# Graph attention: blocks of two halves with 64 nodes each, and products for pairs of tiles

### What is the reference?

```python
q = (x @ Wq + bq).reshape(n, 8, 16); k, v likewise
scores = sum(q[dst] * k[src], axis=-1) * 16**-0.5 + (edge_features @ We + be)
e = exp(scores - segment_max(scores, dst)[dst])
probs = e / (segment_sum(e, dst) + 1e-10)[dst]
agg = segment_sum(probs[:, :, None] * v[src], dst)
out = layernorm(x + agg @ Wo + bo)
```

### Which lines change?

A block has two halves of 14 tiles each (57 blocks, the last three of 26, 16 and 10 tiles; 1564 tiles instead of 1563). Each half has a window of its own of 64 nodes: half 0 lies in partitions 0 to 63, half 1 in 64 to 127. The 0/1 matrices have 64 columns per tile instead of 128. One product spreads the queries of a pair of tiles, one of each half, and one product sums a pair; of its result only the two diagonal quarters are used, and a further small product folds the sum that crosses from half 0 to half 1. A slot sequence has 7 slots for a block instead of 8; the run maxima go by half, and the sequence of run ends across the partitions has 512 entries instead of 256. Node inputs, codes and outputs are moved by half, two DMAs where there was one.

```diff
-    full = max(2 * QUAD, (P - 7) * E // (N * P))
+    pairs = -(-E // (2 * P))
+    full = max(QUAD, (P // 2 - 7) * E // (N * P))
...
+    W, NH, SEQ = P // 2, 2 * len(TILES), 4 * P
...
-    SLOT = 8
+    SLOT = 7
...
             def build_onehot(q):
...
-                for t in range(t0, t1):
-                    column = FIRST_TILE[b] + t
-                    one = act.activation(distance[:, q % 2, (t - t0) * P:(t - t0 + 1) * P], iota_n[:, :],
+                for u in range(t0, t1):
+                    column = FIRST_TILE[b] + u % 2 * HALF[b] + u // 2
+                    one = act.activation(distance[:, q % 2, (u - t0) * W:(u - t0 + 1) * W], iota_n[:, 0:W],
                                          ACT.Abs, bias=neg_rel[:, column:column + 1])
...
-                act.activation(onehot[:, q % 2, 0:(t1 - t0) * P], distance[:, q % 2, 0:(t1 - t0) * P], ACT.Relu,
+                act.activation(onehot[:, q % 2, 0:(t1 - t0) * W], distance[:, q % 2, 0:(t1 - t0) * W], ACT.Relu,
                                bias=1.0, scale=-1.0).then_inc(s_onehot, 1)
...
-                dve.tensor_tensor_scan(seq_f[:, :], seq_far[:, 0:2 * P + 1], seq_val[:, :], FAR, ALU.add, ALU.max
+                dve.tensor_tensor_scan(seq_f[:, :], seq_far[:, 0:SEQ + 1], seq_val[:, :], FAR, ALU.add, ALU.max
                                        ).then_inc(s_seqf, 1)
...
-                dve.tensor_copy(sums_sb[:, b % 2, :], sums(b)).then_inc(s_sums, 1)
+                for j in range(2):
+                    one = dve.tensor_copy(sums_sb[j * W:(j + 1) * W, b % 2, :], half_sums(b, j))
+                one.then_inc(s_halves, 1)
+
+            def add_folded(b):
+                dve.wait_ge(s_folded, b + 1)
+                dve.tensor_tensor(sums_sb[W:W + 1, b % 2, :], folded(b), sums_sb[W:W + 1, b % 2, :], ALU.add
+                                  ).then_inc(s_sums, 1)
...
-                pe.matmul(ps_t[:, 0:(t1 - t0) * P], node_code[:, :], codes[:, b % CBUF, t0 * P:t1 * P],
+                pe.matmul(ps_t[:, 0:(t1 - t0) * W], node_code[:, :], codes[:, b % CBUF, t0 * W:t1 * W],
                           start=True, stop=True).then_inc(s_bynode, 1)
...
-                for t in range(t0, t1):
-                    one = pe.matmul(ps_q[q % 2][:, (t - t0) * D:(t - t0 + 1) * D],
-                                    onehot_t[:, q % 2, (t - t0) * P:(t - t0 + 1) * P], q_blk[:, b % QBUF, :],
-                                    start=True, stop=True)
+                for k in range((t1 - t0) // 2):
+                    one = pe.matmul(ps_q[q % 2][:, k * 2 * D:(k + 1) * 2 * D], onehot_t[:, q % 2, k * P:(k + 1) * P],
+                                    q_blk[:, b % QBUF, :], start=True, stop=True)
                 one.then_inc(s_byedge, 1)
...
-                for t in range(t0, t1):
-                    one = pe.matmul(sums(b), onehot[:, q % 2, (t - t0) * P:(t - t0 + 1) * P], wv[:, q % 2, t - t0, :],
-                                    start=(t == 0), stop=False)
+
+                for k in range((t1 - t0) // 2):
+                    one = pe.matmul(sums(b), onehot[:, q % 2, k * P:(k + 1) * P],
+                                    wv[:, q % 2, 2 * k:2 * k + 2, :].rearrange("p j w -> p (j w)"),
+                                    start=(t0 + k == 0), stop=False)
                 one.then_inc(s_summed, 1)
...
+            def fold_halves(b):
+
+                pe.wait_ge(s_halves, b + 1)
+                pe.matmul(folded(b), carry_from[0:W, 2 * b + 1:2 * b + 2], sums_sb[0:W, b % 2, :], start=True, stop=True
+                          ).then_inc(s_folded, 1)
...
-                    if at_node(v, 7) is not None:
-                        normalise(at_node(v, 7))
+                    if at_node(v, 8) is not None:
+                        normalise(at_node(v, 8))
```

More of the change, by code:

```diff
@@ L25, in numbered, with tiles_of_halves @@
     return {name: i + 1 for i, name in enumerate(names)}
-def tiles_of_blocks(N, E):
-    tiles = -(-E // P)
-    full = max(2 * QUAD, (P - 7) * E // (N * P))
[L32 to L36, removed]
+def tiles_of_halves(N, E):
+    pairs = -(-E // (2 * P))
+    full = max(QUAD, (P // 2 - 7) * E // (N * P))
+    if pairs <= 4 * full:
+        return [min(full, pairs - t) for t in range(0, pairs, full)]
+    whole = -(-pairs // full) - 2
+    rest = pairs - whole * full
     return [full] * whole + [rest - rest // 2, rest // 2 - rest // 5, rest // 5]
@@ L44, in graph_attention @@
     HD = D // H
-    TILES = tiles_of_blocks(N, E)
+    HALF = tiles_of_halves(N, E)
+    TILES = [2 * half for half in HALF]
     NB, T, NT = len(TILES), TILES[0], sum(TILES)
+    W, NH, SEQ = P // 2, 2 * len(TILES), 4 * P
     FIRST_TILE = [sum(TILES[:b]) for b in range(NB + 1)]
-    SLOT = 8
+    SLOT = 7
     LAG = 5
@@ L63, in graph_attention @@
     WV = D + H
-    ROWS, ROW = dst_row.shape[0], T * P // 2
-    CODE, KNOWN = 5, 3
-    assert 2 * NB <= ROWS <= P and T % 2 == 0
+    ROWS, ROW = dst_row.shape[0], HALF[0] * P
+    CODE, KNOWN = 8, 3
+    assert NH <= ROWS <= P
     STAGES = 6
@@ L152, in graph_attention @@
         y_out = sb("y_out", [P, 2, D])
-        first_row = sb("first_row", [1, NB + 1], I32)
+        first_row = sb("first_row", [1, NH + 1], I32)
         general_i = sb("general_i", [1, 1], I32)
[L155 to L159, removed]
+        ends_i = sb("ends_i", [1, 2 * NH], I32)
+        base_f = sb("base_f", [1, NH + 1])
+        step_f = sb("step_f", [1, NH])
+        last_f = sb("last_f", [1, NH])
+        over = sb("over", [1, 2 * NH])
         found = sb("found", [1, 4])
@@ L182, in graph_attention @@
         part_i = run_max[:, 0:1].bitcast(I32)
-        node_col, node_sq, falls = run_max[:, 2:2 + CODE], run_max[:, 8:9], run_max[:, 9:10]
+        node_col, node_n, node_sq, falls = run_max[:, 2:2 + CODE], run_max[:, 10:11], run_max[:, 11:12], run_max[:, 12:13]
         g_kv = in_kv(GP, 1, 0, KV)
@@ L209, in graph_attention, with half_sums, folded @@
         banks = (ps_q[0], ps_q[1], ps_t, ps_w)
[L210 to L216, removed]
+        turned_ends = ps_s[0:H, 0:SEQ]
+        back_max = ps_s[:, 0:4 * H]
+        turned_drop = ps_s[0:1, 4 * H:5 * H]
+        new_q = ps_s[:, P:P + D]
+        base_ps = ps_e[:, KV:KV + NH]
+        step_ps = ps_e[:, KV + NH:KV + 2 * NH]
+        falls_ps = ps_e[0:1, KV + 2 * NH:KV + 2 * NH + 1]
         code_ps = ps_s[0:CODE, 0:P]
-        assert 2 * NB + KV + 1 <= 512 and EPAIRS * P <= EGROUPS * 512
+        assert 2 * NH + KV + 1 <= 512 and EPAIRS * P <= EGROUPS * 512
         def sums(b):
-            return ps_a[b % 2][:, 0:WV]
+            return ps_a[b % 2][:, 0:2 * WV]
+        def half_sums(b, j):
+            return ps_a[b % 2][j * W:(j + 1) * W, j * WV:(j + 1) * WV]
+        def folded(b):
+            return ps_a[b % 2][W:W + 1, 2 * WV:3 * WV]
         def turned(b):
@@ L250, in graph_attention @@
         s_nodecode = sem("s_nodecode")
-        NODECODE = numbered("squares", "high", "columns", "rows")
+        NODECODE = numbered("numbers", "squares", "high", "columns", "rows")
         s_const = sem("s_const")
@@ L310, in in_seq, with by_half @@
         def in_seq(a):
-            return a[:, 1:2 * P + 1].rearrange("h (p e) -> h e p", e=2)
+            return a[:, 1:SEQ + 1].rearrange("h (j p e) -> h j e p", j=2, e=2)
+        def by_half(a, n):
+            return [by_head(a, n).rearrange("p h (s j) -> p j h s", j=2)[:, j] for j in range(2)]
         def columns(b, t0, t1):
@@ L371, in load_codes @@
                     sync.wait_ge(s_bynode, FIRST[b - CBUF + 1])
-                n = TILES[b] * P
-                sync.dma_start(codes[0:KNOWN, b % CBUF, 0:n], code_table[:, b * T * P:b * T * P + n]
-                               ).then_inc(s_code[b % CBUF], 16)
+                n = HALF[b] * P
+                for j in range(2):
+                    row = 2 * b + j
+                    sync.dma_start(codes[j * KNOWN:(j + 1) * KNOWN, b % CBUF, 0:n], code_table[:, row * ROW:row * ROW + n]
+                                   ).then_inc(s_code[b % CBUF], 16)
             def load_edges(b):
@@ L554, in exponentials @@
                     act.wait_ge(s_carried, b - 1)
-                act.activation(ps_w[:, 0:n], run_fwd[:, 0:n], ACT.Exp)
-                act.activation(weight[:, b % 2, 0:n], run_fwd[:, 0:n], ACT.Exp)
+                t = HALF[b]
+                for j in range(2):
+                    shifted = by_head(run_fwd, 2 * t)[:, :, j * t:(j + 1) * t]
+                    act.activation(by_half(ps_w, 2 * t)[j], shifted, ACT.Exp)
+                    act.activation(by_half(weight[:, b % 2, :], 2 * t)[j], shifted, ACT.Exp)
                 act.activation(keep[:, :], turned_drop, ACT.Exp).then_inc(s_weights, 1)
@@ L599, in _ @@
                         copy_q(chain(v, 6) + QBUF)
[L600 to L601 removed]
                     if at_node(v, 4) is not None:
[L603 removed]
+                        copy_turned(at_node(v, 4))
+                    if at_node(v, 5) is not None:
```

(94 more changed lines are left out.)

182 lines of the change are left out of this document (95 added, 87 removed).

### What did one profiled run look like?

How to read it: one execution, slowest core, us unless ns; L and a number is a source line. 1 busy time by engine, 2 the same in 40 slices (tenths; PEclk the granted TensorE clock), 3 DMA queues, 4 the chain that set the end, 5 groups by cost and what they waited for, 6 DMA issues and landing times.

```text
span 2068.0 us, 30062 instructions
## 1 busy us (share of the span) xinstructions
PE 1471.3 (71%) x8396; PEld 1171.8 (57%) x8499; DVE 1296.7 (63%) x3263; ACT 1106.3 (53%) x3304; POOL 1514.5 (73%) x1577
## 2 busy tenths in 40 slices
PE   5677777677677776776766777767767767687676
PEld 4455565565565555655655556556556555565564
DVE  5356666666666666566666666666666666666675
ACT  0145555555565555555555555555555556555564
POOL 5777777777777777777777777777777777777760
PEclk8678879888788798897888887888888888878786
DMA  8544444444444444444444445444444444444430
GB/s 290 173 128 129 129 152 129 129 151 129 137 143 129 152 129 128 152 129 135 146 129 149 131 129 152 128 130 151 129 146 134 129 152 129 129 152 129 143 114 13
DMA packets 104337, 285.11 MB, mean 138 GB/s; under 512 B 28940, under 2 KB 43821, under 8 KB 97644
## 3 DMA queue, kind: packets, MB, share of 16 engines
q0 software_dynamic: 75024, 204.97, 34.0%
q1 hardware_dynamic: 26436, 71.54, 10.2%
q10 hardware_dynamic: 2712, 6.67, 0.9%
HBM read 271.83 MB, written 11.23 MB: 137 GB/s over the span
## 4 chain that ended last, share of the span: by engine, by line
POOL 70%; issue 23%; PE 3%; DMA 1%; DVE 1%; ACT 1%; ACTq 0%; POOLq 0%; DVEq 0%
POOL kv_buf L460 70%; PE ps_a L1108 1%; DMA kv_buf<-kv_table,src_i 1%; PE ps_q L1038 1%; DMA kv_table<-kv_buf 1%; DVE wv L747 1%; ACT distance L525 0%; PE ps_t L1038 0%; PE ps_w L1038 0%; DMA bias_row<-in_L_gnn_bv 0%; ACT onehot L531 0%; PE ps_q L1073 0%; PE ps_a L1154 0%; PE ps_a L1155 0%; DVE seq_f L821 0%
## 5 line engine op out<-in xcount | busy, mean ns | idle before, releaser
L460 POOL DMA_INDIRECT kv_buf<-kv_table,src_i x1563 | 1491.1, 954 | 494.3 <-issue 467.9
L1108 PE MATMUL ps_a<-wv,onehot 128*128 128x136 f32 x3126 | 541.3, 323 | 321.4 <-ACT onehot L531 311.9
L1108 PEld LDWEIGHTS ps_a<-wv,onehot 128*128 128x128 f32 x3126 | 490.2, 225 | 395.5 <-ACT onehot L531 374.3
L727 DVE TENSOR_TENSOR prod<-ps_q,kv_buf 128x512 f32<-128x512 f32 (+1 forms) x418 | 274.1, 656 | 686.4 <-issue 369.1
L516 ACT ACTIVATE onehot_t<-ps_t 128x512 f32<-128x512 f32 (+1 forms) x418 | 235.7, 564 | 626.9 <-PE ps_t L1062 607.9
L1073 PE MATMUL ps_q<-q_blk,onehot_t 128*128 128x128 f32 x3126 | 503.1, 311 | 81.5 <-DVE prod L727 73.2
L1073 PEld LDWEIGHTS ps_q<-q_blk,onehot_t 128*128 128x128 f32 x3126 | 456.8, 223 | 101.0 <-issue 95.9
L525 ACT ACTIVATE distance<-iota_n,neg_rel 128x128 f32<-128x128 f32 x1563 | 502.1, 394 | 0.0
L747 DVE TENSOR_TENSOR wv<-kv_buf,ps_w 128x512 f32<-128x512 f32 (+1 forms) x418 | 266.9, 639 | 9.3 <-PE ps_a L1108 7.8
L737 DVE TENSOR_REDUCE score<-prod 128x32 f32<-128x512 f32 (+1 forms) x418 | 268.8, 643 | 5.5
L531 ACT ACTIVATE onehot<-distance 128x512 f32<-128x512 f32 (+1 forms) x418 | 251.6, 602 | 13.2
(11 more groups left out here) (138 smaller groups left out, 1241.5 us busy)
## 6 DMA issues: line engine op xcount, KB each, us to landing
edge_f<-in_edge_blk SPq DMA_DIRECT2D x51, 1024.0 KB, 5.5
kv_buf<-kv_table,src_i POOLq DMA_INDIRECT x1563, 2.8
kv_table<-kv_buf ACTq DMA_DIRECT2D x12, 512.0 KB, 4.7
xt_blk<-in_x_t SPq DMA_DIRECT2D x54, 64.0 KB, 2.2
out<-y_out SPq DMA_DIRECT2D x54, 64.0 KB
kv_buf<-in_x_perm SPq DMA_DIRECT2D x5, 512.0 KB, 8.8
code_table<-kv_buf SPq DMA_DIRECT2D x1, 1260.0 KB, 8.4
codes<-code_table SPq DMA_DIRECT2D x51, 22.5 KB
```

The source lines that it names most:

```text
L460: pool.indirect_dma_start(kv_buf[:, b % NBUF, t, :], None, kv_table, bass.IndirectOffsetOnAxis(ap=src_i[:, column:column + 1], axis=0)).th ...
L727: dve.tensor_tensor(prod[:, q % 2, 0:n * D].rearrange("p (t d) -> p t d", d=D), ps_q[q % 2][:, 0:n * D].rearrange("p (t d) -> p t d", d=D) ...
L1108: one = pe.matmul(sums(b), onehot[:, q % 2, (t - t0) * P:(t - t0 + 1) * P], wv[:, q % 2, t - t0, :], start=(t == 0), stop=False)
```

### What were the times without the change?

| what | us |
|---|---|
| median of 3 runs (2066.59 to 2069.88) | 2067.83 |
| the profiled execution | 2069.89 |
| its span in the profile | 2068.0 |
| GpSimd busy | 1514.5 |
| TensorE busy, matmul | 1471.3 |
| TensorE busy, weight load (overlaps) | 1171.8 |
| VectorE busy | 1296.7 |
| ScalarE busy | 1106.3 |

### What did the forecast say?

The prediction took GpSimd's gathers, 1.25 us a tile, to bound the kernel: 2067.8 us before, + 1.3 for one more gather, - 4 for a shorter end, = 2065 us, with 2054 to 2077 to hold it 8 times in 10.

### Faster or slower?

The changed kernel takes 2255.4 us (median of 8 runs, 2250.2 to 2260.9) against 2069.4 us of the kernel before beside it: a ratio of 1.09, 95% interval 1.0885 to 1.0915. It is 9% slower. The profiled execution of the changed kernel has a span of 2263.5 us, 195.5 us more than the 2068.0 us before. An execution that fell in the chip's slower state, with a lower clock and a longer time, is left out of the medians and ratios here.

The account below looks back on a forecast made before the run.

Parts of the forecast that it names:

- GpSimd bounds the kernel.: GpSimd's 1563 gathers run without a pause, 1.25 us each with issue, from 44.8 to 2010.8 us; gathers are 70% of the chain.
- VectorE at 319 us of 500 and TensorE at 363 have room, and the buffers let gathers run several steps ahead, so the steady stretch stays at 1.25 us a tile.: Steady stretch: work added on VectorE, with 513-column scans, a fold per block and 57 blocks, leaves gathers at 1.25 us a tile.
- What it lightens is off that path.: Halved activations of 128 and 512 columns and half the weight loads for sums and spreads lie outside GpSimd's chain of gathers.
- The scans and the fold add 3 to 5 us at the end.: After the last gather's start, the longer scans and the fold add an estimated 3 to 5 us.
- The change does not touch a gather: On GpSimd, each gather stays as it was; the change only adds one, 1564 tiles, for +1.25 us.
- The end is 4 us shorter.: The about 57 us after the last gather's start become 4 us shorter through cheaper steps, with much doubt.
- The slower outcome that the prediction named: Larger last blocks and the longer crossing-maxima chain outweigh cheaper steps: end 8 us longer, about 2077 us; slower by over 0.2%: 0.20.

### Why was the prediction wrong?

I forecast 2065 us, within 2054 to 2077, and leaned to no change; the kernel takes 2255.4 us, 9% more.

**The main cause.** SyncE's queue has one fixed order, and in it the next block's edge load stands behind the store of an old block's rows. The change makes these rows come one slot later (the fold of the two halves), and with 7 slots for a block instead of 8 three more slots of distance are gone, so that 2 slots instead of 6 lie between the rows and the edge terms that need the load. It also puts two stores, the second waiting 2.6 us for the first, and two node loads in front of the edge load. The edge load thus became part of a closed loop of 38.9 us a block (6.6 us from the rows to the edge load's issue, 5.2 us to the edge terms, 27.1 us of the engines' work to the next rows), against 35 us for the block's 28 gathers; TensorE waits 513.9 us for edge features (before: no such wait) and GpSimd 178.0 us for buffers (before: 7.9). With the edge load alone moved a block ahead of that store, nothing else changed, the kernel takes 2090.8 us, which is 164.6 of the 187.4 us that it lies above the 2068.0 us of the kernel before. With SyncE's order kept and the rows made one slot earlier it takes 2104.8 us. The added work on VectorE alone is not the cause, since both of these kernels keep it; its longer scans are a part of the loop's length (about 1.1 us a block), which no run took out with the loop closed. The Trainium skill, "DMA: Bandwidth & Descriptors", section "Anatomy of one DMA — SWDGE (gpsimd) path", says that a DMA's wait on a semaphore is made by the issuing sequencer before dispatch; the trace agrees, for the edge load is always issued behind a store for whose rows SyncE stood waiting 1702.7 us in all.

**"GpSimd bounds the kernel."** True of the kernel before, and true again with the edge load moved. The gather itself did not change (median 946 ns in both).

**"VectorE at 319 us of 500 and TensorE at 363 have room, and the buffers let gathers run several steps ahead, so the steady stretch stays at 1.25 us a tile."** This is the step that failed. It measures room by busy shares, and a loop of waits does not show in a busy share. In the changed kernel VectorE is busy 328 and TensorE 334 us of 500, hardly fuller than before, and the spacing is 38.9 / 28 = 1.39 us a tile. The buffers did let gathers run ahead, and so the waits of GpSimd come late (the first for a buffer that is longer than 0.31 us ends at 670 us); but a lead is spent once, and every block after that costs the loop. The step left out SyncE altogether: its waits and its order were not read, though the change moves the slot of the rows, shortens the round of slots, and doubles the stores and node loads, all of which act on that queue.

**"What it lightens is off that path."** Right for the kernel whose loop is opened, where GpSimd has 71% of the chain. The activation of one tile's distances went from 394 to 340 ns, that of the 0/1 matrix from 602 to 416 ns, TensorE's weight loads from 1171.8 to 948.9 us; none of it shows there in the time. In the changed kernel itself TensorE has 24% and ScalarE 6% of the chain, so there the lighter work is part of the loop; what it saved was not measured.

**"The scans and the fold add 3 to 5 us at the end."** About right for the end, but the larger price was left out. The scans over run ends went from 683 to about 1217 ns each. With the edge load moved, cutting them to half their columns (which leaves out the crossing maxima of a sequence's second half) takes the end of the profiled execution from 60.2 to 56.1 us, 4.1 us less. But they cost over the whole span too: with the edge load moved the gathers are busy 1510.0 us instead of 1491.1, and with the scans cut 1497.9; the time falls by 14.9 us to 2075.9. "The change does not touch a gather" was wrong by this much, and with the loop opened alone the 2090.8 us would still lie above the forecast range.

**"The end is 4 us shorter."** In the changed kernel it is 29.7 us longer (86.9 us): the blocks still in flight when the gathers stop go at the loop's pace. With the edge load moved it is 60.2 us and with the rows one slot earlier 61.0, so 3.0 and 3.8 us longer than before and not 4 shorter: the cheaper steps did not outweigh what was added there. The slower outcome that the prediction named, an end 8 us longer by larger last blocks, is not what happened either.

**What the experiments' own sizes showed.** Two partial cuts took back less than their length in the loop: with only the second store moved behind the edge load about 120 us (from 2255.4 to 2132.8) and not some 175, with only the node loads moved behind it 78 us (to 2177.1) and not 126. And the kernel before, with its rows five slots later, has the same wait for the edge load (516.8 us) but loses 44 us only, because its loop of 38.0 us stands against gathers of 37.7. The changed kernel's loop has 3.8 us more from the rows to the edge load (6.6 for 2.8 us, with two stores and two node loads for one of each), 2.3 less from the edge terms to the rows (27.1 for 29.4), and only 35 us of gathers beside it. A loop's cost is its length less the floor beside it. I had priced a slot at the gathers' pace, 37.7 us for 8 slots or 4.7 us each; in that kernel the 7 slots from the edge terms to the next rows took 29.4 us, 4.2 each. For the node loads the rest can be found: 2.4 us a block went in front of the edge load, but its landing rose from 5.1 to 6.2 us, while the node loads' transfers ran beside it and their landing rose from 2.1 to 4.6 us; that the one slowed the other is argued from these figures, not tested alone. For the second store it stays open.

### What carries over to other kernels?

When a change shortens a software pipeline by a slot or lengthens one of its stages, list for every queue, the DMA-issuing ones too, which load stands behind which wait, and how many slots lie between what releases it and who needs it: a load that does not depend on a result should not stand behind the store of that result. Compare the round trip of such a loop with the time of the bounding engine per block; the busy shares do not show it. Here TensorE waited some 515 us for edge loads in two kernels, and one of them lost 44 us by it, the other some 187; so test it by opening the loop, not by the size of the wait.

### What did the runs show of the hardware?

GpSimd's indirect gathers last longer when they begin while VectorE is inside certain operations. From 300 to 1750 us, in the kernel with the edge load moved, 42 gathers begin inside the first of the two 8x513 scans, when 513 ns of it are left on average, and exceed 946 ns by 319 ns; 42 begin inside the second, with 187 ns left, and exceed it by 2 ns; 40 begin inside the conversion of the 512 run ends, with 265 ns left, and exceed it by 134 ns. The 361 gathers that begin inside a product, a weighting or the reduction to scores exceed it by 1 ns (worked out from the start and length of each instruction in the timeline). In these rows it counts how much of the operation is left when the gather begins. With the scans cut to 257 columns the gathers' busy time fell by 12.1 us. The Trainium skill, "VectorE: DVE Perf Modes", section "Two Vector instructions with no wait between them", speaks of a second SBUF read interface that VectorE shares with GpSimd and that an operation with two SBUF inputs reads through. The scans have two SBUF inputs and fit that, and so do the products and weightings, of whose inputs one lies in PSUM. The 128x224 scans of each block have two SBUF inputs as well and stretch hardly any gather of this kernel, but here gathers begin before the first of them or in the last 181 ns of the second (42 gathers, 14 ns longer); in the changed kernel with the rows one slot earlier 19 gathers begin inside the second with 475 ns left, and they exceed 946 ns by 171 ns. So the form of the scan is not what sets the long ones apart. The conversion has one SBUF input only, so two inputs are not the whole of the reason; the rest stays open.

The granted TensorE clock of the changed kernel, as a share of full speed, is 0.78 from 1000 to 1500 us, that of the kernel before 0.84, and with the edge load moved it is 0.85. It does not simply follow TensorE's wait for the edge load: the kernel before with its rows five slots later has that wait (516.8 us) at 0.85, and the changed kernel with the rows one slot earlier has 168.6 us of it at 0.81. In the latter 150.6 of the lost microseconds are back, so a lower clock is not what most of the loss comes from; what lowers it stays open.
